# Reordering the instruction streams of a Fourier-correlation attention and mixture-of-experts kernel

### Which function is being tuned?

```python
x = x + tanh(g_xattn) * xattn(layernorm(x), ctx, ctx)        # x: 4 x 512 x 256
x = x + tanh(g_ffn) * ffn(layernorm(x))

def xattn(queries, keys, values):                            # 16 heads of 16
    q, k, v = queries @ Wq.T + bq, keys @ Wk.T + bk, values @ Wv.T + bv
    corr = irfft(rfft(q) * conj(rfft(k)), n=512).mean(-1)    # per head, over its 16 columns
    weights, delays = top_k(corr, 6)
    w = softmax(weights)
    out = sum over the 6 delays of w * (v shifted in time by the delay)
    return out @ Wo.T + bo

def ffn(x):                                                  # 8 experts, the best one per token
    probs = softmax(x @ router_w.T + router_b)
    e = argmax(probs)
    return (expert_w[e] @ x + expert_b[e]) * max(probs)
```

### Which lines change?

No operation is added or taken away; the places of some calls in the engines' lists change. On GpSimd the four `add_bias` calls go behind `correlate(3)` and `convolve(1)`, `correlate(3)` goes ahead of `convolve(1)`, and the first four `finish_blocks` of round 0 go behind the scatters of round 1. On ScalarE `x_spectrum(2)` goes behind `normalise_x(3)` and `router(1)` ahead of the block work. On VectorE `split_biases` goes from ahead of `rank(0)` to behind `correlate(2)`, `correlate(3)` ahead of `convolve(1)`, `router(0)` ahead of `convolve(3)`, `probabilities` ahead of `slots`, and round 1's `slots` and `probabilities` ahead of the first finished blocks. On TensorE one half of `k_spectrum(2)` goes between `head_sums(1)` and `correlations(0)`, one half of `v_spectrum(3)` between `head_sums(3)` and `correlations(1)`, and `ranks(1)` ahead of the experts.

```diff
 GpSimd
             correlate(1)
+            correlate(2)
+            convolve(0)
+            correlate(3)
+            convolve(1)
             add_bias(0)
             add_bias(1)
-            correlate(2)
+            convolve(2)
             add_bias(2)
-            convolve(0)
             add_bias(3)
-            convolve(1)
-            correlate(3)
-            convolve(2)
             convolve(3)
...
             scatter(0, range(TILES))
-            finish_blocks(0, range(0, 4))
             sorted_tokens(1)
             scatter(1, range(TILES))
-            finish_blocks(0, range(4, BLOCKS))
+            finish_blocks(0, range(BLOCKS))
             finish_blocks(1, range(BLOCKS))
 ScalarE
             c_spectrum(3)
-            x_spectrum(2)
             log_root(3, "var_ok", "ln_ok", "rs_ok")
             normalise_x(3)
+            x_spectrum(2)
             gate()
...
             log_root(3, "var2_ok", "ln2_ok", "rs2_ok")
+            router(1)
             blocks_norm(0, 0)
             blocks_norm(0, 1)
             blocks_out(0, 0)
             blocks_norm(0, 2)
             blocks_out(0, 1)
-            router(1)
 VectorE
             x_combinations(3)
-            split_biases()
             rank(0)
             weight_combinations(0)
             correlate(2)
+            split_biases()
             weights_low(0)
             convolve(0)
+            correlate(3)
             convolve(1)
-            correlate(3)
             correlation_spectra(1)
...
+            router(0)
             convolve(3)
-            router(0)
+            probabilities(0)
             slots(0)
-            probabilities(0)
             residual(2)
...
             router(1)
+            probabilities(1)
+            slots(1)
             blocks_final(0, 0)
-            slots(1)
-            probabilities(1)
 TensorE
-            def k_spectrum(b):
+            def k_spectrum(b, chunks=range(C)):
                 pe.wait_ge(s["wlo_ok"], 1)
-                for m in range(C):
+                for m in chunks:
...
             head_sums(1)
+            k_spectrum(2, (0,))
             correlations(0)
-            k_spectrum(2)
+            k_spectrum(2, (1,))
             q_spectrum(2)
...
             head_sums(2)
-            v_spectrum(3)
+            v_spectrum(3, (0,))
             head_sums(3)
+            v_spectrum(3, (1,))
             correlations(1)
...
             logits(3)
+            ranks(1)
             first = experts_of_blocks(0)
             turn_blocks(0, 0)
             turn_blocks(0, 1)
             experts(0, 0, first)
-            ranks(1)
```

More of the change, by code:

```diff
@@ L948, in k_spectrum, with v_spectrum @@
                     project(k_ps[m], 0, m, b, "k_done")
-            def v_spectrum(b):
+            def v_spectrum(b, chunks=range(C)):
                 pe.wait_ge(s["wlo_ok"], 2)
-                for m in range(C):
+                for m in chunks:
                     wait(pe, "k_ok", (1, 2, 3, 3)[b], 2 * m + 2)
```

### Where does the old version spend its time?

How to read it: one execution, slowest core, us unless ns; L and a number is a source line. 1 busy time by engine, 2 the same in 40 slices (tenths; PEclk the granted TensorE clock), 3 DMA queues, 4 the chain that set the end, 5 groups by cost and what they waited for, 6 DMA issues and landing times. The chain is left out here.

```text
span 220.1 us, 2694 instructions
## 1 busy us (share of the span) xinstructions
PE 179.7 (82%) x876; PEld 138.9 (63%) x876; DVE 120.5 (55%) x342; ACT 73.1 (33%) x158; POOL 80.8 (37%) x77
## 2 busy tenths in 40 slices
PE   8989899998949999589998895588399960499950
PEld 8958477891626758344876784477288850388830
DVE  2597999944885438403367968987318340013330
ACT  2265255429152322200332130222457400845200
POOL 0144070600804473400001203275004777766772
PEclk9999999996985999967999999998569996559995
DMA  6997970008999000000000000022921326922231
GB/s 211 338 366 204 314 307 6 0 3 205 183 152 188 0 3 1 0 0 0 3 0 0 0 0 0 3 98 97 291 72 51 112 107 175 390 86 98 102 112 48
DMA packets 23309, 23.80 MB, mean 108 GB/s; under 512 B 5088, under 2 KB 20960, under 8 KB 23040
## 3 DMA queue, kind: packets, MB, share of 16 engines
q1 hardware_dynamic: 21088, 17.57, 29.9%
q0 software_dynamic: 2208, 6.07, 7.6%
HBM read 13.57 MB, written 10.06 MB: 107 GB/s over the span
## 5 line engine op out<-in xcount | busy, mean ns | idle before, releaser
L1108 PE MATMUL bank<-ew_raw,m 128*128 x120 | 32.8, 404 | 0.0
L1108 PEld LDWEIGHTS bank<-ew_raw,m 128*128 128x128 f32 x120 | 22.5, 207 | 2.5
L337 POOL TENSOR_TENSOR vprod<-cc 128x512 f32<-128x512 f32 x4 | 7.0, 1738 | 45.6 <-DVE cc L640 45.6
L1089 PE MATMUL bank<-small,x_f 128*128 128x128 f32 x60 | 11.6, 324 | 14.7 <-ACT x_f L505 12.1
L363 POOL DMA_INDIRECT out_dram<-early x15 | 14.4, 960 | 19.0 <-DVE early L833 15.4
L833 DVE SCALAR_TENSOR_TENSOR v_sb<-bank,v_sb 128x256 f32<-128x256 f32 x15 | 6.6, 479 | 25.6 <-PE bank L1108 25.5
L350 POOL DMA_INDIRECT sorted_x<-x_rows,index x16 | 15.6, 973 | 11.3 <-DVE x_rows L787 6.7
L1089 PEld LDWEIGHTS bank<-small,x_f 128*128 128x128 f32 x60 | 8.4, 165 | 17.5 <-issue 16.1
L363 POOL DMA_INDIRECT out_dram<-v_sb x15 | 14.4, 960 | 6.1 <-DVE v_sb L833 3.3
L327 POOL TENSOR_TENSOR prod<-m 128x512 f32<-128x512 f32 x4 | 6.8, 1698 | 26.5 <-DVE m L640 26.5
L1039 PE MATMUL bank<-ctx_sb,inv 128*128 128x256 f32 x64 | 14.8, 384 | 0.0
(11 more groups left out here) (164 smaller groups left out, 371.3 us busy)
## 6 DMA issues: line engine op xcount, KB each, us to landing
sorted_x<-zero SPq DMA_DIRECT2D x4, 960.0 KB, 11.0
ctx_sb<-ctx_dram SPq DMA_DIRECT2D x4, 512.0 KB, 6.2
x_rows<-x_dram SPq DMA_DIRECT2D x4, 512.0 KB, 8.5
ew_raw<-ew_dram SPq DMA_DIRECT2D x1, 2048.0 KB, 13.6
early<-sorted_x SPq DMA_DIRECT2D x3, 520.0 KB, 4.7
v_sb<-sorted_x SPq DMA_DIRECT2D x3, 520.0 KB, 5.7
inv<-inv_table_dram SPq DMA_DIRECT2D x1, 1024.0 KB, 9.7
w_raw<-wqk_dram SPq DMA_DIRECT2D x1, 512.0 KB, 7.1
```

Source lines behind the costliest of these rows:

```text
L1089: mm = nc.tensor.transpose(block_ps[:, (n % 2 * C + c) * P:(n % 2 * C + c + 1) * P], normed[:, k % SLOTS, (n % 2 * C + c) * P:(n % 2 * C + ...
L1108: mm = matmul(ps, halves[k % SLOTS][:, (n % 2 * C + c) * P:(n % 2 * C + c + 1) * P], w, start=False, stop=(c == C - 1))
```

### How fast was the old version?

| what | value |
|---|---|
| time, median of 3 runs | 222.53 us (222.52 to 223.81) |
| the profiled execution: its own time, its span | 221.87 us, 220.1 us |
| TensorE matmul busy | 179.7 us (82%) |
| VectorE busy | 120.5 us (55%) |
| GpSimd busy | 80.8 us (37%) |
| ScalarE busy | 73.1 us (33%) |
| mean granted TensorE clock | 0.894 |

### Faster or slower?

New time over old: 0.896, so faster.

The kernel takes 199.22 us, median of 4 runs (198.24 to 200.76), against 222.53 us before: a ratio of 0.896, 95% interval 0.888 to 0.904. The profiled execution took 199.77 us, with a span of 198.0 us against 220.1. Busy times hardly move, except that TensorE's fall by 9.0 us with the same 876 instructions: its clock was granted at 0.948 of full speed on average, against 0.894.

What follows compares the result with a forecast made beforehand. Bound ahead of the experts by a TensorE chain stopping twice for VectorE or GpSimd, behind them by GpSimd's indirect-DMA issue; 5 + 2.5 + 3 + 2 + 8 + 1 = 21.5 us, less 1, giving 202 us, between 196 and 210.

Steps and rivals of the forecast that it cites:

- First stop: TensorE ahead of the weights' turn, with `rank(0)` behind `split_biases`: the turn moves from 64.66 to about 59.5, 5 us.
- Full clock for the twelve products: `v_spectrum(1)`, behind the weights' turn: the slow clock vanishes with the 2.81 us of idle, about 2.5 us.
- Second stop: `head_sums(3)` waited 2.48 us for GpSimd and the correlation 0.59 for a copy; closing both gives 3 us.
- a faster second correlation: `correlations(1)` on TensorE: if the clock holds, its 6.27 us shrink by at most half, counted as 2 us.
- `router(0)` ahead: `router(0)` placed ahead of `convolve(3)`: perhaps 1 us gained.
- the moved additions: Bias additions now meet the token statistics on VectorE: 1 us taken off the gain.
- Tail: Behind `router(1)`: round 1's scatters begin 12 us earlier, four blocks behind them cost 5 us, some waits close; about 8 us.

### Why was the prediction right?

The prediction was 202 us, between 196 and 210; the time is 199.22. Its parts, by the two traces:

- **First stop, 5 us for the weights' turn (TensorE's transpose of the delay weights): 4.8 us** (64.66 to 59.83), or 5.1 counted from the head sums ahead of it (16.95 to 11.86). The prediction laid all of it on the place of the bias split ahead of `rank(0)`. The wait there was only 2.81 us, so TensorE's own products ended near 61.85, and not near the 59.5 that the prediction said TensorE's work would allow: the size came out right partly by luck. About 2.1 us came from another move, the half of a projection put between the head sums and the first correlation: with the product halves put back alone, that correlation took 5.29 us and not 3.62, and the turn came 13.92 us after the head sums. The other 3.0 us are that wait, and the place of the bias split names half of its cause. The split took 5.2 us there because two bias additions ran on GpSimd at the time. Putting the split back alone left the turn where it was (11.83 us after the head sums, against 11.86), and putting two additions back alone moved it by 0.45 us. So what the change took away is the meeting of the two; no run put both back, so this rests on the rows of before and on the two single runs.
- **Full clock for the twelve products behind that turn (`v_spectrum(1)`), 2.5 us: 2.7 us.** The stretch between the weights' turn and the next transform shrank by that much, and the granted clock in it rose from 0.50 to 1.00. That the wait ahead of it had brought the clock down is read from the two traces; no run put the wait back.
- **Second stop, 3 us, and a faster second correlation, 2 us: 3.65 and 2.65 us.** This is TensorE's wait for GpSimd ahead of `head_sums(3)`, and the correlation behind it. Here the sum was too small: the correlation went from 6.27 to 3.62 us, at a granted clock of 0.56 and then 1.00. Two different moves are needed for it. With `correlate(3)` put back alone, TensorE waited 3.85 us and lost 3 more to the clock; with the product halves put back alone, there was no such wait, and each correlation still took 5.29 us and not 3.62. Their gains overlap, so the 7.1 and 4.3 us that these two runs lost do not add up.
- **`router(0)` ahead, 1 us, less 1 us for the moved additions: together 0.2 us.** The first router's scatters began 15.9 us earlier, against 13.9 at the output spectrum, but that gain did not reach the second router: its last products, `logits(3)`, began 1.0 us earlier by this stage and then took 3.55 us and not 2.80, at the lower clock. One small operation of the token statistics took 1.51 us, against 0.17, beside a moved addition, as the prediction feared.
- **Tail, 8 us: 8.0 us.** Round 1's scatters began 3.6 us behind the router and not 15.2, so 11.5 earlier; four transfers at 1.27 us that stood ahead now come behind, and 1.5 us of waits closed: 11.5 - 5.1 + 1.5 = 7.9. Putting the tail back alone lengthened this stage by 8.2 us. That GpSimd's issue sets the end, and not TensorE, was argued in the prediction and is shown by the run in which zero products on TensorE made round 1's blocks 6.3 us late: the last transfer came 2.4 us late.

The sum was 20.5 us; the spans differ by 22.1 and the medians by 23.3. The mis-sized term is the second stop with its correlation, 6.3 us against 5; the rest of the gap is within the spread of the runs (220.0 to 223.8 for the kernel before).

The main cause of the result is thus twofold. Ahead of the output spectrum the change took 14.1 us, from a TensorE that waits less for the other engines and keeps its clock: roughly half of it is waits, and about 7 us are the two correlations and the twelve products at full clock (1.67, 2.65 and 2.7 us). Behind the second router it took 8.0 us, from GpSimd's transfers, which start 3.6 us behind the router and not 15.2 and then run without a gap to the end.

### What carries over to other kernels?

Price a stage by the engine that issues without a gap to the end, and ask whether a reordering lets that queue start sooner; what the other engines do inside their slack is free (of 6.3 us put on TensorE, 3.8 did not show). The idle time ahead of an operation bounds how much earlier closing that wait can bring it: 2.81 us here for the weights' turn, and what came beyond it had another cause. A small operation of VectorE can stand still for as long as a GpSimd operation that it meets, so a list that looks harmless alone can cost several microseconds in company: separate the two in time, or let VectorE's operation read PSUM (two that did kept their length beside an addition, 0.69 and 0.72 us). Where TensorE has narrow products and short waits in a row, put wide products that are due anyway between them: here that gave 1.67 us for each correlation.

### What did the hardware show?

- A VectorE operation can stand still until a GpSimd operation ends. In the kernel before, the first two operations of the bias split took as long as the additions beside them, on VectorE and GpSimd:

```profile
55.62 2.42 DVE L714 TENSOR_TENSOR early<-small,eb_sb 128x256 f32<-128x256 f32 x1 [1.83 <-ACT eb_sb L541]
58.08 2.33 DVE L716 TENSOR_SCALAR early<-early,small 128x256 f32<-128x256 f32 x1
60.44 0.48 DVE L718 SCALAR_TENSOR_TENSOR eb_sb<-eb_sb,small,early 128x256 fp32r<-128x256 f32 x1
```

```profile
55.37 4.88 POOL L345 TENSOR_TENSOR x_rows<-x_rows,small 128x1024 f32<-128x1024 f32 x2 [13.28 <-ACT small L484]
```

  They end at 58.04 and 60.41; the two additions take 2.44 us each and end near 57.8 and at 60.25. Alone the two take 0.43 and 0.35 us. The second reads a single SBUF tensor and was held as well, which I had not foreseen. The Trainium skill says it in "SBUF — State Buffer", section "Who interferes with whom": a VectorE instruction with two SBUF inputs contends with a GpSimd instruction that reads SBUF, so does one in a two-port mode, and whichever issues first holds the ports that both use for its whole length. The traces agree for VectorE as the later one, by the lengths above; that the second operation ran in a two-port mode no run shows.
- The clock fell in two ways. Behind a wait of 3.85 us the narrow head sums took 3.58 us and not 1.85, at a granted clock of 0.50 (1.2 GHz); and behind head sums and a wait of only 0.58 us a correlation of wide products took 5.29 and not 3.62, at a mean granted clock of 0.68. With wide products between head sums and correlation, and no wait, the clock was 1.00 through both. The Trainium skill ("TensorE: Matmul & The Clock Gate", section "HAM oscillation — how this bites in real kernels") tells of matmuls that run at the lower clock behind waits for DMA. The traces agree in the first way, where TensorE waited for GpSimd's products.
- The same products can run at either level without any change near them. `logits(3)`, with a wait of 0.89 or 0.90 us ahead of it in every trace, took 1.92 us in three of the eight kernels here, 2.80 in one and 3.46 to 3.56 in four. Two of them, the changed kernel (3.55 us, granted clock 0.50) and the one with its tail put back (1.92 us, 1.00), have the same lists up to there. By this, and by the projection that took 5.2 or 5.3 us and not 3.62 in two kernels, the stage between the output spectrum and the second router varied from 52.4 to 55.3 us, so that differences of 1 to 2 us in the time of a kernel were no measure of what had been changed.
